# The transposed x of the last four sequences read by element-wise DMA, with the first transposes, a set of statistics and some copies moved

**Trace summary.** The page is one execution under the profiler, slowest core; times in us unless marked ns, Lnnn a source line. Parts: engine busy times, 40 slices in busy tenths (PEclk is TensorE's granted clock), DMA queues, the critical chain, the costliest instruction groups (busy, mean ns, idle before and its releaser), DMA issues.

```text
span 344.9 us, 5888 instructions
## 1 busy us (share of the span) xinstructions
PE 338.6 (98%) x1944; PEld 290.9 (84%) x1944; DVE 222.0 (64%) x389; ACT 220.3 (64%) x560; POOL 147.0 (43%) x139
## 2 busy tenths in 40 slices
PE   8999999999999999999999999999999999999995
PEld 7788888888888888888888888889888888888884
DVE  6757757563555665455566455586685888579795
ACT  2773565657576656756664775676589635876592
POOL 2461329736634973654496464477541100000000
PEclk9999999999999999999999999999999999999999
DMA  6953003100300310030030003010000000000011
GB/s 213 353 171 124 2 0 122 63 1 3 122 0 0 122 61 0 0 122 0 1 121 0 0 0 122 2 61 1 3 0 2 0 2 0 0 2 1 1 62 61
DMA packets 12338, 16.53 MB, mean 48 GB/s; under 512 B 720, under 2 KB 8992, under 8 KB 12320
## 3 DMA queue, kind: packets, MB, share of 16 engines
q1 hardware_dynamic: 12048, 16.12, 14.0%
q10 hardware_dynamic: 272, 0.18, 0.2%
HBM read 15.25 MB, written 1.05 MB: 47 GB/s over the span
## 4 chain that ended last, share of the span: by engine, by line
PE 71%; issue 20%; DVE 5%; ACT 2%; POOL 1%; POOLq 0%; ACTq 0%; DVEq 0%
PE bank L1271 15%; PE bank L1273 15%; PE bank L1272 14%; PE bank L1365 8%; PE bank L1348 7%; PE bank L1354 4%; PE bank L1486 2%; PE bank L1501 1%; ACT prob L585 1%; PE bank L1314 1%; DVE yT L1006 1%; PE bank L1318 1%; PE bank L1319 1%; DVE stats L836 1%; DVE hid_lo L921 1%
## 5 line engine op out<-in xcount | busy, mean ns | idle before, releaser
L585 ACT ACTIVATE prob<-bank,negmax 128x128 f32<-128x128 f32 x128 | 45.5, 366 | 23.9 <-DVE negmax L1042 23.9
L391 POOL TENSOR_TENSOR prob<-prob,rinv 128x512 f32<-128x512 f32 x32 | 36.3, 1134 | 56.5 <-DVE rinv L1055 56.1
L1365 PEld LDWEIGHTS bank<-probT,vals 128*128 128x128 f32 x256 | 33.3, 191 | 3.1 <-issue 0.8
L980 DVE SCALAR_TENSOR_TENSOR o_lo<-bank,bias,o_hi 128x512 fp32r<-128x512 f32 x32 | 23.8, 744 | 16.6 <-ACT o_hi L538 16.6
L538 ACT ACTIVATE o_hi<-bank,bias 128x512 fp32r<-128x512 f32 x32 | 22.0, 686 | 18.8 <-PE bank L1365 18.8
L1365 PE MATMUL bank<-probT,vals 128*128 128x128 f32 x256 | 33.9, 275 | 0.0
L488 POOL TENSOR_TENSOR xr<-raw_qk,xt 128x256 f32<-128x256 f32 x1 | 0.7, 723 | 65.9 <-ACT raw_qk L818 65.9
L350 POOL TENSOR_TENSOR wqk_lo<-raw_qk,wqk_hi 128x512 fp32r<-128x512 f32 x15 | 19.4, 1292 | 18.4 <-ACT wqk_hi L493 18.4
L585 ACT ACTIVATION_READ_ACCUMULATOR prob<-bank,negmax 128x1 f32 x128 | 26.1, 204 | 0.0
L1271 PE MATMUL bank<-wv_hi,x_hi 128*128 128x512 f32 x62 | 25.9, 418 | 0.0
L1055 DVE RECIPROCAL rinv<-rowsum 128x4 f32<-128x4 f32 x32 | 5.7, 177 | 31.2 <-ACT prob L585 31.2
(11 more groups left out here) (227 smaller groups left out, 973.0 us busy)
## 6 DMA issues: line engine op xcount, KB each, us to landing
raw_qk<-in_L_cond_qkv_w_dram SPq DMA_DIRECT2D x6, 512.0 KB, 4.6
raw_v<-in_L_cond_qkv_w_dram SPq DMA_DIRECT2D x4, 512.0 KB, 4.5
raw_o<-in_L_cond_out_w_dram SPq DMA_DIRECT2D x4, 512.0 KB, 3.5
t_w<-in_L_cond_ada_w_dram SPq DMA_DIRECT2D x1, 1024.0 KB, 9.6
raw_w<-in_L_cond_ffn_w_dram SPq DMA_DIRECT2D x2, 512.0 KB, 7.1
t_raw<-in_L_ffn_W_fc_dram SPq DMA_DIRECT2D x4, 256.0 KB, 3.8
t_raw<-in_L_ffn_W_proj_dram SPq DMA_DIRECT2D x4, 256.0 KB, 4.0
raw_qk<-in_L_cond_ffn_w_dram SPq DMA_DIRECT2D x1, 1024.0 KB, 4.8
```

Of the source, the lines that this page charges most:

```text
L391: nc.gpsimd.tensor_tensor(e, e, rinv[:, j % 2, :].unsqueeze(2).broadcast_to([P, SQ, P]), ALU.mult).then_inc(norm_done, 1)
L585: e = nc.scalar.activation(prob[:, j % 2, s, :], bank[BS][:, s * P:(s + 1) * P], ACT.Exp, bias=negmax[:, j % 2, s:s + 1], accum_out=rowsum ...
L980: nc.vector.scalar_tensor_tensor(out=lo[:, :], in0=bank[BO][:, :], scalar=bias[:, bass.ds(HG * G + VB + j % HG, 1)], in1=hi[:, :].bitcast( ...
L1365: m = nc.tensor.matmul(bank[BO][:, s * P:(s + 1) * P], vals[:, b, h], probT[:, s, :], start=True, stop=True)
```

**Timings so far.**

- time, median of 3 runs: 346.74 us (346.39 to 347.19)
- the profiled execution, its span: 346.74 us, 344.9 us
- PE busy: 338.6 us (98%)
- PE weight load busy: 290.9 us (84%)
- DVE busy: 222.0 us (64%)
- ACT busy: 220.3 us (64%)
- POOL busy: 147.0 us (43%)
- granted TensorE clock: full in all slices
- DMA: 12338 packets, 16.53 MB

**Reference program.**

```python
ada = (cond @ ada_w + ada_b)[:, None, :]
shift1, scale1, gate1, shift2, scale2, gate2 = split(ada, 6)
x1 = ln(x) * (1 + scale1) + shift1
q, k, v = split(x1 @ qkv_w + qkv_b)            # 16 heads of 128
attn = softmax(q k^T * 128**-0.5) v
y = x + gate1 * (attn @ out_w + out_b)
x2 = ln(y) * (1 + scale2) + shift2
y = y + gate2 * (gelu(x2 @ ffn_w1 + ffn_b1) @ ffn_w2 + ffn_b2)
h = relu(y @ ternary(W_fc).T) ** 2
out = x + (h * rsqrt(mean(h**2) + eps)) @ ternary(W_proj).T
```

**Change tried.**

- On SyncE, each pass of the loop over the weight groups issues two loads that read one sequence of quad 1 from DRAM with its two axes exchanged, 4 bytes at a time, behind the load of raw_o and ahead of those of the ternary weights. The last sequence's two loads are issued behind the loop, ahead of the load of ffn_w1. VectorE's add of x waits for them with the new semaphore xT1_in. The transposes of xt of quad 1 on TensorE and their copy on ScalarE are gone.
- At the start the transposes of sequences 0 and 1 stand ahead of the adaLN product, and two of the small products that keep TensorE awake are gone. The product of the third value block is cut in two around the transposes of quad 1, and ScalarE's copy of that block follows its modulation.
- In the last group's unit 6 the transposes of y follow the product of k, and VectorE takes the statistics of quad 0 ahead of the reciprocal of the row sums.
- In the pair units the first of three passes of the second output half stands ahead of p4.
- Near the end VectorE's sums of sequences 2 and 3 come later, and ScalarE's first square root one place earlier.

```diff
@@ sync
                 sp.dma_start(raw_o[:, :, :], out_v[bass.ds(G + 1, 1)].rearrange("g p a d -> p (g a) d")).then_inc(wo_in, 16)
+                for k in range(KD):
+                    sp.dma_start(xT[:, k, bass.ds((G + SQ) * P, P)],
+                                 x[bass.ds(G + SQ, 1), :, k * P:(k + 1) * P].rearrange("b t p -> p (b t)"), allow_slow_non_contiguous=True).then_inc(xT1_in, 16)
                 sp.wait_ge(t_cast, G + 1)
...
+            for k in range(KD):
+                sp.dma_start(xT[:, k, (B - 1) * P:B * P], x[B - 1, :, k * P:(k + 1) * P].rearrange("t p -> p t"), allow_slow_non_contiguous=True).then_inc(xT1_in, 16)
             sp.wait_ge(wqk_l, HG * NG)
@@ scalar
-                    act.wait_ge(xt0_done, KD - k)
+                    act.wait_ge(xt0_done, 2 * KD - k)
...
+            modulate(1, SHIFT1, SCALE1, bank[6:8])
             keep_v(2, 3, V_FIRST[2])
-            modulate(1, SHIFT1, SCALE1, bank[6:8])
             keep_v(3, 4, V_FIRST[3])
...
-                if c == 1:
-                    copy_xT(1, (bank[BE], bank[BS]))
...
-                ternary_square(1, c)
                 if c == 1:
                     square_root(0)
+                ternary_square(1, c)
@@ vector
             def add_x(quad):
-                dve.wait_ge(xT_done, quad + 1)
-                dve.wait_ge(xT1_done, 1)
+                if quad:
+                    dve.wait_ge(xT1_in, 16 * KD * SQ)
+                else:
+                    dve.wait_ge(xT_done, 1)
+                    dve.wait_ge(xT1_done, 1)
...
+                if last and j == UG - 2:
+                    dve.wait_ge(gt_mm, 1)
+                    stats_of(2)
                 dve.wait_ge(exp_done, i + 1)
                 nc.vector.reciprocal(rinv[:, j % 2, :], rowsum[:, j % 2, :]).then_inc(rinv_done, 1)
...
-                if last and j == UG - 2:
-                    dve.wait_ge(gt_mm, 1)
-                    stats_of(2)
...
-                if c == 5:
-                    finish(2)
-                    finish(3)
             add_squares(1, NC - 1)
             ternary_r_lo(1, NC - 1)
+            finish(2)
+            finish(3)
             row_scale(1)
@@ tensor
                 project(bank[banks[0]], 0, a, quad).then_inc(q_mm, 1)
-                if between:
-                    between()
+                if last:
                     pe.wait_ge(p_done, UG * G + UG - 2)
                 project(bank[banks[1]], 1, a, quad).then_inc(k_mm, 1)
...
                 out_half(*before(G, j, 2), 0)
+                out_half(*before(G, j, 2), 1, (0,))
                 pair_p4(g, a)
-                out_half(*before(G, j, 2), 1)
+                out_half(*before(G, j, 2), 1, (1, 2))
...
-                    qk_products(HG - 1, G, 1, (BQ, BV), between=extra)
+                    qk_products(HG - 1, G, 1, (BQ, BV), last=True)
+                    extra()
...
                     pe.wait_ge(exp_done, NU)
-                    transpose_raw(1, (bank[BE], bank[BS]))
                     transpose_p(i, j % 2)
...
+            def transpose_first(seqs, k):
+                dst = bank[6:8] if seqs[0] else (bank[BV], bank[BO])
+                for s in seqs:
+                    if s < SQ - 1:
+                        pe.wait_ge(xn0_done, s + 1)
+                    else:
+                        pe.wait_ge(xn_done, 1)
+                    m = nc.tensor.transpose(dst[k][:, s * P:(s + 1) * P], xn[:, s, k * P:(k + 1) * P], ident[:, :])
+                m.then_inc(xt0_done, 1)
+
+            keep_awake(5)
+            transpose_first((0, 1), 1)
+            transpose_first((0, 1), 0)
             pe.wait_ge(small_cp, 2)
             pe.wait_ge(ada1_in, 16)
             ada_product(0, GATE1, ada_w1, bank[5])
-            transpose_x(0, bank[0:2])
+            transpose_first((2, 3), 1)
+            transpose_first((2, 3), 0)
...
+            third_value(0)
             transpose_x(1, bank[6:8])
+            third_value(1).then_inc(v_mm, 1)
```

More of the change, by code:

```diff
@@ L187, in adaln_block @@
         xn0_done, xt0_done, m1_d, m1_a = sem("xn0_done"), sem("xt0_done"), sem("m1_d"), sem("m1_a")
+        xT1_in = sem("xT1_in")
         hi1_d, hi1_a, hi0_d, xT1_done = sem("hi1_d"), sem("hi1_a"), sem("hi0_d"), sem("xT1_done")
@@ L595, in before @@
                 return (G, j - 1) if j else (G - 1, UG - 1)
[L597 to L601, removed]
             def w1_hi_part(n):
@@ L846, in normalise @@
                 if e == 1:
-                    dve.wait_ge(xt0_done, SQ // 2)
+                    dve.wait_ge(xt0_done, 2 * KD)
                 if e > 1:
@@ L1278, in project, with qk_products @@
                                              x_hi[:, k, cols(quad)], x_lo[:, k, cols(quad)]) for k in range(KD)])
-            def qk_products(a, G, quad, banks=(BQ, BK), between=None):
+            def qk_products(a, G, quad, banks=(BQ, BK), last=False):
                 pe.wait_ge(wqk_l, HG * G + a + 1)
                 project(bank[banks[0]], 0, a, quad).then_inc(q_mm, 1)
-                if between:
-                    between()
+                if last:
                     pe.wait_ge(p_done, UG * G + UG - 2)
@@ L1366, in pv, with out_half @@
                 m.then_inc(pv_mm, 1)
-            def out_half(G, j, c):
+            def out_half(G, j, c, parts=(0, 1, 2)):
                 a, quad = j % HG, j // HG
@@ L1375, in out_half @@
                 hi, lo = head_output(j)
-                m = split_mm(bank[BY + c][:, :], [(wo_hi[:, a, c * P:(c + 1) * P], wo_lo[:, a, c * P:(c + 1) * P],
-                                                   hi[:, :], lo[:, :])], start=a == 0, stop=a == HG - 1)
-                if c == KD - 1:
+                w = slice(c * P, (c + 1) * P)
+                pairs = (wo_hi[:, a, w], hi), (wo_hi[:, a, w], lo), (wo_lo[:, a, w], hi)
+                for n in parts:
+                    m = nc.tensor.matmul(bank[BY + c][:, :], pairs[n][0], pairs[n][1][:, :], start=a == 0 and n == 0,
+                                         stop=a == HG - 1 and n == 2, skip_group_check=True)
+                if c == KD - 1 and 2 in parts:
                     m.then_inc(out_mm, 1)
@@ L1505, in transpose_x @@
             def transpose_x(e, dst):
[L1506 to L1517, removed]
+                src = xn2 if e >= NQ else xn1
                 pe.wait_ge(xn_done, e + 1)
@@ L1522, in transpose_x @@
                 m.then_inc(xt_done, 1)
-            keep_awake(7)
+            def transpose_first(seqs, k):
[10 more added lines that the diff above has]
+            transpose_first((0, 1), 0)
             pe.wait_ge(small_cp, 2)
@@ L1570, in first_values, with third_value @@
                 m.then_inc(v_mm, 1)
+            def third_value(k):
+                return split_mm(bank[V_FIRST[2]][:, :], [(x_hi[:, k, 2 * P:3 * P], x_lo[:, k, 2 * P:3 * P], wv_hi[:, k, :], wv_lo[:, k, :])],
+                                start=k == 0, stop=k == KD - 1)
             first_qk()
@@ L1576, in _ @@
             pe.wait_ge(xT_done, 1)
-            v_block(0, 2, V_FIRST[2])
+            third_value(0)
             transpose_x(1, bank[6:8])
+            third_value(1).then_inc(v_mm, 1)
             scores(0, 1)
@@ L1682, in _ @@
                 if c == 6:
-                    pe.wait_ge(xT_done, 2)
                     transpose_y(1)
```

**Outcome.** Change in run time: -0.35%.

| | before | after |
|---|---|---|
| time, median | 346.74 us (346.32 to 347.19, 10 runs) | 345.72 us (345.11 to 346.02, 10 runs) |
| span of the profiled execution | 344.9 us | 343.9 us |
| PE busy | 338.6 us | 337.7 us |
| DMA packets | 12338 | 143538 |
| queue q1, share of 16 engines | 14.0% | 34.9% |

The ratio is 0.9965, 95% interval [0.9948, 0.9981]: 1.0 us faster. The forecast was 387 us, 41 us of it a stall behind the element-wise loads. The loads are there, and nothing stalls.

What follows compares the result with a forecast made beforehand. TensorE was taken to bound the kernel. From 346.7 us, small terms gave -0.4 us (between -1.0 and +0.4) and a stall behind the element-wise loads +41 us: 387 us, range 345 to 510.

Steps and rivals of the forecast that it cites:

- a stall behind the element-wise loads: Before the first feed-forward weights: four loads at 22 ns a packet take 90 us, so ScalarE, then TensorE, wait 41 us.
- a single-element packet costs 15 to 35 ns: Element-wise loads of x in the weights' queue: estimated price per packet, making two loads a group 31 to 72 us.
- The bound used, 40 ns: Upper price per packet, from 272 ACT queue packets averaging 660 bytes; at it the kernel would take about 520 us.
- The point, 22 ns: Price per single-element packet used for the 387 us: the four loads ahead of the feed-forward weights take 90 us.
- the prediction's own threshold, 12 ns a packet: Before the first feed-forward weights: some 49 us are left for four loads, so above 12 ns a packet ScalarE stalls.
- the way named to the other side: Packets below 12 ns all hide and only work taken off TensorE counts: 346.0 us; within 0.2% had chance 0.18.
- most of the 0.87 us of transposes taken from TensorE turns into a wait: Before the product opening the feed-forward part: removing eight transposes of x saves 0.87 us, mostly lost waiting for the modulated quad.
- which was to stay at 3.6 us: Distance from the transposes of the normalised quad to the first feed-forward product, claimed unchanged without the transposes of x.
- the layer norm's statistics: Last group: statistics wait for transposes of y running about 1.4 us later, so the normalised quad comes perhaps 0.3 us later.
- the start gives 0.3 to 0.4 us: Kernel start: two warm-up matmuls traded against transposes drawn forward, estimated to gain 0.3 to 0.4 us.

**Why the prediction was wrong.**

**The main cause of the measured 1.0 us** (346.74 us before, 345.72 us after) is two small edits to which the prediction gave no gain. The larger: VectorE's output sums of two sequences moved behind the last sums of squares. The stretch of the trace before the last sum of squares is 0.69 us shorter (40.02 us instead of 40.71). With this move, and that of a square root beside it, undone the stretch is 40.71 us again, and the changed kernel took 346.19 us. The other: the product of the third value block was cut in two around the transposes of the second four sequences, and ScalarE's copy of the block put behind its modulation, so that TensorE no longer waits for the modulated data. The trace of a kernel with that edit alone has 0.53 us less up to 41 us; its time, a ratio of 0.9992 [0.9980, 1.0004], is too coarse to show it. In the loop, the 200 us behind that, the change gains at most 0.13 us, seen in every profile of the whole change and of it with one part undone, and in none of the kernels with a single part of it. The first output pass drawn ahead of another product is the edit left for it; it wasn't run alone. Together these make 1.2 us from the first query product on, of which this profile's start, 0.23 us later, hides a part.

**The step that failed: a single-element packet costs 15 to 35 ns, so the loads ahead of the feed-forward weights stall ScalarE for 41 us.** A packet measured 8.8 ns on its DMA engine, and 10.6 ns counted by the time of the queue, ordinary loads between included. The bound used, 40 ns, came from packets of 660 bytes on average on another queue; nothing in the trace of before set a floor. The point, 22 ns, was put in the middle of that open range, although the prediction's own threshold, 12 ns a packet, lay below all of the 15 to 35 ns. The threshold itself held: at 8.8 ns the weights landed at 218.8 us, ahead of the 227.9 us at which they are used. With each load issued twice they landed at 258.1 us, ScalarE waited 30.7 us and the kernel took 375.72 us. The mechanism was right, and the size of one term wrong by a factor of 2.5 against the 22 ns used.

**Near by luck: the way named to the other side, 346.0 us.** It said that packets below 12 ns all hide, which is what happened, and that only the work taken off TensorE then counts, some 0.7 us. That work gave nothing: with the loads in place of the transposes alone the ratio was 1.0001 [0.9991, 1.0012], and with the new start alone 1.0002 [0.9991, 1.0013]. The measured 345.72 us came from the two edits above.

**Right: most of the 0.87 us of transposes taken from TensorE turns into a wait.** In fact all of it did. With the loads in place of the transposes and nothing else changed the kernel took 346.85 us, and with the transposes put back into the changed kernel it took 345.35 us. From the transposes of the normalised four sequences to the product of probabilities and values behind the first feed-forward products it is 5.25 us without the transposes of x in between and 5.26 us with them: TensorE waits there for ScalarE's modulated and rounded copy. The distance to the first feed-forward product itself, which was to stay at 3.6 us, fell from 258.70 - 254.91 = 3.79 us to 258.76 - 255.31 = 3.45 us; the products behind it took up the rest.

**Right in sign, too large: the layer norm's statistics, moved ahead of a reciprocal but behind later transposes, make the normalised sequences come 0.3 us later, not earlier.** From the scores at 243 us to the transposes of the normalised sequences it is 11.60 us before, 11.63 us after and 11.64 us in the changed kernel with the transposes of x put back: 0.04 us at most, at the edge of what the profiles tell.

**Wrong: the start gives 0.3 to 0.4 us.** Alone it gave a ratio of 1.0002 [0.9991, 1.0013]. The adaLN product, behind the transposes drawn forward, ended 0.5 us later in that profile, and the four transposes saved behind it were spent. The first query product stood between 10.70 and 11.52 us in the eight profiles, old starts and new mixed. The changed kernel and the one with the transposes of x put back start alike and have 11.38 and 10.87 us, at a full granted clock in both; what sets that is open, and a single profile can't judge this stretch.

**Left out: the third value block and the tail.** The cut in that block and the two edits near the end were described and not costed. The page's share of VectorE, 64%, hides that from 329.04 to 339.9 us it works without a pause.

**What to carry to other kernels.**

Before taking work off a bound engine, look at what the next instruction waits for: work that fills a latency is free, and removing it buys nothing, as with the 0.87 us of transposes here. An unknown price is best turned into a threshold first (here 12 ns a packet), and where the threshold lies inside the open range (here anything up to 40 ns), the chances should be split there rather than a point taken from the middle. Near the end, put what only the output needs behind what the last reduction needs: two output sums moved so gave 0.69 us.

**What the runs showed that was not expected.**

- Element-wise loads of 4 bytes run at 8.8 ns a packet and engine, and a transposed read of 128x128 float32, 1,024 elements an engine, costs the queue some 10 us. Hidden behind other work, 131,200 such packets alone left the time at a ratio of 1.0001 [0.9991, 1.0012].
- The issue of the loads holds SyncE's queue: 388 ns for the first of a pair, up to 10,798 ns for the next. The 1 MB load behind them took 7844 ns to issue, though it was issued at 206.1 us as before (206.5 us), and landed 12.7 us later instead of 4.8. The same load in the kernel before:

```profile
L328 SPq DMA_DIRECT2D raw_qk<-in_L_cond_ffn_w_dram x1: 379/379/379, 206.5 to 206.5; - x1
```

- A stall costs more than itself. With every load twice TensorE waited 27.8 us, until 260.2 us, and the kernel took 30.0 us more. The granted clock fell to 1.2 GHz (0.50) while TensorE stood still, and was back to full in the stretch from 268 us on; the eight score products behind the wait took 2.05 us instead of 1.05. The stretches (the last three columns are the granted clock, the DMA share and GB/s), then those products:

```profile
220.00:228.00 8.00, 8.00 (x52) 7.11 (x51) 6.96 (x11) 5.24 (x14) 6.92 (x6) 1.00 0.86 8
228.00:240.00 12.00, 4.38 (x24) 3.58 (x22) 2.69 (x4) 0.00 (x0) 0.93 (x1) 0.78 0.91 7
240.00:258.00 18.00, 0.00 (x0) 0.00 (x0) 0.00 (x0) 0.00 (x0) 0.00 (x0) 0.50 0.93 82
258.00:264.00 6.00, 3.77 (x15) 3.61 (x16) 2.73 (x5) 4.13 (x14) 3.55 (x3) 0.50 0.09 31
264.00:268.00 4.00, 4.00 (x21) 3.42 (x21) 0.70 (x2) 2.12 (x10) 3.12 (x3) 0.83 0.00 0
268.00:280.00 12.00, 12.00 (x77) 10.41 (x75) 9.05 (x21) 7.57 (x25) 5.62 (x6) 1.00 0.01 2
```

```profile
260.23 2.05 PE L1351 MATMUL bank<-k1T,q1T 128*128 128x128 f32 x8 [27.84 <-ACT prob L594]
```

The Trainium skill, page TensorE: Matmul & The Clock Gate, section Part 1: The HAM clock gate (the "warmup" mystery), has two levels of this clock, 1.2 and 2.4 GHz, and none between. The trace agrees: 0.50 in the stall and 1.00 on both sides of it, with 0.78 and 0.83 only as means over stretches in which the level changed.
